# Middle layers: attention over the 192 keys of a half tile, in float32 on 64x64 array tiles, with queries normalised ahead of turning

**Profile.** One profiled execution on the slowest core, in us unless ns is written; L12 is line 12 of the kernel. 1 busy time (PEld: TensorE's weight loads), 2 busy tenths in 40 slices (PEclk: granted clock), 3 DMA queues, 4 the chain that ended last, 5 costly groups with the idle time before them and its releaser, 6 DMA issues. The chain is left out here.

```text
span 2476.9 us, 57692 instructions
## 1 busy us (share of the span) xinstructions
PE 2342.8 (95%) x20630; PEld 2105.6 (85%) x20630; DVE 1950.2 (79%) x5972; ACT 1530.6 (62%) x3567; POOL 1274.5 (51%) x1129
## 2 busy tenths in 40 slices
PE   5999999978999999999989999999879999999998
PEld 4888888877899989989888999999868888888887
DVE  5888888857898998989889999989567655775555
ACT  3777777745778778778677877877556113631111
POOL 2232233226676666667657667667247335743333
PEclk9999999988999999999999999999989999999999
DMA  2111221122233232232323323322343012321111
GB/s 78 32 38 39 72 88 60 32 79 68 74 99 93 78 99 91 80 118 86 111 87 96 93 79 97 93 79 91 101 156 99 31 42 93 104 64 35 35 35 43
DMA packets 223633, 189.84 MB, mean 77 GB/s; under 512 B 22388, under 2 KB 205816, under 8 KB 222328
## 3 DMA queue, kind: packets, MB, share of 16 engines
q1 hardware_dynamic: 204632, 176.52, 22.6%
q10 hardware_dynamic: 18720, 9.64, 1.4%
HBM read 90.60 MB, written 44.04 MB: 54 GB/s over the span
## 5 line engine op out<-in xcount | busy, mean ns | idle before, releaser
L1282 POOL TENSOR_TENSOR b_sb_probs<-b_sb_probs,b_sb_r_sum 128x512 f32<-128x512 f32 x256 | 269.2, 1072 | 332.5 <-DVE b_sb_r_sum L1535 332.5
L2052 POOL TENSOR_TENSOR c_kern_lo<-c_kern,c_kern_hi 128x512 fp32r<-128x512 f32 x128 | 178.8, 1398 | 301.1 <-ACT c_kern_hi L2146 301.1
L1366 ACT ACTIVATE b_sb_probs<-b_sb_probs,b_sb_neg_top,b_sb_r_norm 128x256 f32<-128x256 f32 x512 | 301.0, 590 | 2.1 <-DVE b_sb_neg_top L1502 1.2
L2146 ACT ACTIVATE c_kern_hi<-c_kern 128x512 fp32r<-128x512 f32 x128 | 80.9, 632 | 323.2 <-DVE c_kern L2266 323.2
L43 PE MATMUL psum<-b_sb_fT_lo,b_sb_w_hi 128*128 128x256 f32 x704 | 204.7, 291 | 1.4 <-DVE b_sb_fT_lo L1573 1.4
L43 PE MATMUL psum<-c_kern_lo,c_v_hi 128*128 128x512 f32 x512 | 199.6, 390 | 0.2
L45 PE MATMUL psum<-b_sb_fT_hi,b_sb_w_hi 128*128 128x256 f32 x704 | 199.6, 284 | 0.0
L45 PE MATMUL psum<-c_kern_hi,c_v_hi 128*128 128x512 f32 x512 | 199.5, 390 | 0.0
L44 PE MATMUL psum<-c_kern_hi,c_v_lo 128*128 128x512 f32 x512 | 199.3, 389 | 0.0
L44 PE MATMUL psum<-b_sb_fT_hi,b_sb_w_lo 128*128 128x256 f32 x704 | 199.3, 283 | 0.0
L1494 DVE CUSTOM_DVE_ANT_0 b_sb_probs<-psum,b_sb_mask 128x256 f32<-128x256 f32 x512 | 193.8, 417 | 2.0 <-PE psum L1679 1.6
(11 more groups left out here) (323 smaller groups left out, 8466.3 us busy)
## 6 DMA issues: line engine op xcount, KB each, us to landing
b_sb_kT_hi<-b_sb_kT_hi SPq DMA_DIRECT2D x64, 256.0 KB, 2.7
b_sb_kT_lo<-b_sb_kT_lo SPq DMA_DIRECT2D x64, 256.0 KB, 3.1
b_sb_v_prev<-b_sb_v_now SPq DMA_DIRECT2D x64, 256.0 KB, 2.5
Y<-b_sb_y SPq DMA_DIRECT2D x128, 128.0 KB, 2.4
b_sb_res<-Y SPq DMA_DIRECT2D x64, 128.0 KB, 3.0
b_sb_x_f<-Y SPq DMA_DIRECT2D x128, 64.0 KB, 2.1
b_sb_res_f<-Y SPq DMA_DIRECT2D x64, 128.0 KB, 2.5
U<-c_u_out SPq DMA_DIRECT2D x16, 512.0 KB, 4.6
```

Of the source, the lines that this page charges most:

```text
L1282: pool.tensor_tensor(p, p, r_sum[b][:, 2 * m:2 * m + 2, None].broadcast_to([P, 2, 2 * P]), ALU.mult)\
L1366: ins = act.activation(probs[b][:, n, :], probs[b][:, n, :], ACT.Exp, bias=neg_top[b][:, n:n + 1], scale=r_norm[b][:, h:h + 1], accum_out= ...
L2052: pool.tensor_tensor(kern_lo[i % RING][:], kern[i % RING][:], kern_hi[i % RING][:].bitcast(F32), ALU.subtract)\
L2146: act.activation(kern_hi[i % RING][:], kern[i % RING][:], ACT.Copy).then_inc(hi_ready, 1)
```

**Timings so far.**

| stretch or line | what | figure |
|---|---|---|
| whole span | busy: PE, DVE, ACT, POOL | 2342.8, 1950.2, 1530.6, 1274.5 us |
| 100 to 1800 us | busy: PE, DVE, ACT, POOL | 1619.93, 1463.14, 1257.11, 931.78 us |
| 100 to 1800 us | granted clock of PE | 0.98 |
| L1494, DVE | mask and maximum, 128x256, eight a stage pair | 417 ns each |
| L1502, DVE | negated maximum, 128x2, four | 231 ns each |
| L1485, L1489, DVE | low parts of keys and queries, 128x512 | 682, 677 ns |
| L1528, DVE | turned probabilities to SBUF, 128x512, two | 674 ns each |
| L1366, ACT | exponentials, 128x256, eight | 590 ns each |
| L1268, POOL | keys times inverse norm, 128x512 | 1055 ns |
| L1282, POOL | probabilities times inverse sum, 128x512, four | 1076 ns each |

**Computes.**

```python
def _layer(x, wqkv, qs, ksc, wo, lg, lb, w1, b1, w2, b2):
    q, k, v = jnp.split(shift_token(x) @ wqkv, 3, axis=-1)   # to 8 heads of 64
    q, k = rotary_xpos(l2norm(q) * qs, l2norm(k) * ksc)      # t / max(|t|, 1e-12)
    x = x + local_attention(q * 8, k, v) @ wo
    ...                                                      # layernorm, w1, a * gelu(g), w2
# local_attention: a window of 128 queries sees its own 128 keys and the 128 before
sim = jnp.einsum('bhwid,bhwjd->bhwij', bq, bk)
mask = (i < j) | (i > j + WINDOW) | (j == -1)
attn = jax.nn.softmax(jnp.where(mask, -jnp.finfo(sim.dtype).max, sim), axis=-1)
out = jnp.einsum('bhwij,bhwjd->bhwid', attn, bv)
```

**Modification.**

- Scores: `qT` and `kT` stay in float32, without high and low parts. Each half tile of 64 queries is multiplied with the 192 keys that it can see (one matmul of 64 rows, 64 columns and 192 moving columns in place of half of three of 64 x 128 x 256).
- The queries are multiplied by their inverse norm on POOL before they are turned; the exponential's scale is -1 and the mask's reduction gives the negated maximum, so the small negations are gone. Scores and probabilities have 192 columns a head.
- Probabilities are turned in three blocks of 128 (64 keys of two heads each), not four.
- Values are multiplied on 64x64 tiles, four blocks of keys a head, and alternate between two buffers; two DMAs copy halves to the other half of the partitions. The result goes to two banks (`o0`, `o1`), which are copied out separately.
- All five order lists are rearranged.

```diff
@@ POOL
 def project_q(t, b):
     ...
+    pool.wait_ge(sum_q[b], t + 1)
+    pool.wait_ge(r_ready[0][b], t + 1)
+    pool.tensor_tensor(q, q, r[:, :, None].broadcast_to([P, B_HEADS, B_HD]), ALU.mult).then_inc(qk_ready[b], 1)
@@ ACT
-    ins = act.activation(probs[b][:, n, :], probs[b][:, n, :], ACT.Exp, bias=neg_top[b][:, n:n + 1],
-                         scale=r_norm[b][:, h:h + 1], accum_out=row_sum[b][:, n:n + 1])
+    ins = act.activation(probs[b][:, n // 2, :, n % 2, :], probs[b][:, n // 2, :, n % 2, :], ACT.Exp, bias=neg_top[b][:, n:n + 1],
+                         scale=-1.0, accum_out=row_sum[b][:, n:n + 1])
@@ DVE
-def turn_qk(t, b):
-    ...
-def negate(t, b, m):
-    ...
 def top_of(t, b, m, j):
     n = 2 * m + j
     return dve.tensor_tensor_reduce(
-        out=probs[b][:, n, :], in0=ring.out(t, (f"s{m}", b), 512)[:, j * 256:(j + 1) * 256],
-        in1=mask[:, min(t % NT, 1), :], scale=1.0, scalar=-3.0e38, op0=ALU.add, op1=ALU.max,
-        accum_out=top[b][:, n:n + 1])
+        out=probs[b][:, m, :, j, :],
+        in0=ring.out(t, (f"s{m}", b), 512)[:, j * B_SPAN:(j + 1) * B_SPAN].rearrange("p (i k) -> p i k", i=B_BLOCKS),
+        in1=mask[:, min(t % NT, 1), :].rearrange("p (i k) -> p i k", i=B_BLOCKS), scale=-1.0, scalar=3.0e38, op0=ALU.add, op1=ALU.min,
+        accum_out=neg_top[b][:, n:n + 1])
@@ PE, score
-for w, x, part in ((qT_hi[b], kT_lo[b], 0), (qT_lo[b], kT_hi[b], 1), (qT_hi[b], kT_hi[b], 2)):
+for half, to in ((0, HIGH), (1, LOW)):
+    first = B_HALF * half
     for m in ms:
-        low = 64 * (m % 2)
-        ins = pe.matmul(ring.out(t, (f"s{m}", b), 512)[:, j * 256:(j + 1) * 256],
-                        w[low:low + 64, i, :], x[low:low + 64, i, :],
-                        start=(part == 0), stop=(part == 2))
+        at = (LOW, HIGH)[m % 2]
+        ins = pe.matmul(ring.out(t, (f"s{m}", b), 512)[to, j * B_SPAN:(j + 1) * B_SPAN],
+                        qT[b][at, i, first:first + B_HALF], kT[b][at, i, first:first + B_SPAN],
+                        start=True, stop=True)
@@ PE, turned_p
-for i in range(4):
+for i in range(3):
     ...
@@ PE, values
-pe.wait_ge(v_kept[b], 16 * t)
+pe.wait_ge(v_moved[b], 32 * t + 32)
-for c in range(pairs):
-    for half, v in ((0, v_prev[b]), (1, v_now[b])):
-        for h in (2 * c, 2 * c + 1):
-            low = B_HD * (h % 2)
-            ins = pe.matmul(ring.out(t, ("o", b), 512)[low:low + B_HD, c * P:(c + 1) * P], v[:, h, :],
-                            pT[b][:, 2 * slot_of[h] + half, :], start=(half == 0), stop=(half == 1))
+for q in range(2):
+    for n, (block, cols, queries) in enumerate((
+            (1, slice(3 * B_HALF, 5 * B_HALF), slice(0, P)), (2, slice(B_HALF, 3 * B_HALF), slice(0, P)),
+            (0, slice(5 * B_HALF, 6 * B_HALF), LOW), (3, slice(0, B_HALF), HIGH))):
+        of = (t + block // 2 + 1) % 2
+        for r, m in ((0, 2 * q), (0, 2 * q + 1), (1, 2 * q), (1, 2 * q + 1)):
+            at, to, h = (LOW, HIGH)[r], (LOW, HIGH)[m % 2], 4 * q + 2 * r + m % 2
+            v = (v_own if block % 2 == r else v_far)[b][of]
+            ins = pe.matmul(ring.out(t, (f"o{r}", b), 2 * P)[to, q * P + queries.start:q * P + queries.stop],
+                            v[at, h, :], pT[b][at, m, cols], start=(n == 0), stop=(n == 3))
```

More of the change, by code:

```diff
@@ L33 @@
 B_INNER = B_HEADS * B_HD
+B_HALF = P // 2
+B_SPAN = B_WIN + B_HALF
+B_BLOCKS = B_SPAN // B_HALF
 B_HID = D * 4 * 2 // 3
@@ L915, in layer_b @@
     order = {
[L916 to L944, removed]
@@ L945, in layer_b @@
-        "pool": [("swap", 4, 5), ("scale", 0, 8), ("load_r", 0, 5), ("scale2", 0, 8), ("scale", 1, 8), ("scale2", 1, 8),
-                 ("project_k", 0, 9), ("moments", 0, 7), ("swap", 2, 9), ("swap", 3, 8), ("swap", 0, 10),
-                 ("project_q", 0, 9), ("project_k", 1, 9), ("project_q", 1, 9), ("swap", 1, 10), ("rope", 0, 10)],
+        "act": [("swap_f", 3, 0), ("mid", 3, -1), ("up", 4, -1), ("project_v", 0, 2), ("turn_h", 0, 3),
+               ("project_v", 1, 2), ("up", 5, -1), ("turn_f", 0, 0), ("turn_qk", 0, 2), ("swap_f", 4, 0), ("mid", 4, -1),
+               ("swap", 1, 3), ("swap", 4, -1), ("turn_h", 1, 3), ("mid", 5, -1), ("scores", 0, 2), ("turn_qk", 1, 2),
+               ("scores2", 0, 2), ("up", 0, 0), ("up", 1, 0), ("swap_f", 0, 1), ("scores", 1, 2), ("project_k", 0, 3),
+               ("scores2", 1, 2), ("project_q", 0, 3), ("project_k", 1, 3), ("load", 0, 4), ("swap", 3, 2),
+               ("swap_f", 5, 0), ("swap", 2, 3), ("turn_p2", 0, 2), ("turn_p2", 1, 2), ("mid", 0, 0), ("mid", 1, 0),
+               ("up", 2, 0), ("swap_f", 1, 1), ("swap_f", 2, 1), ("turn_o", 0, 2), ("mid", 2, 0), ("up", 3, 0),
+               ("load", 1, 4), ("swap", 0, 4), ("project_q", 1, 3), ("turn_o", 1, 2)],
@@ new lines, in layer_b @@
+        "pe": [("up", 1, -3), ("scores", 1, -1), ("scores2", 1, -1), ("down", 0, -4), ("project_k", 0, 0),
+              ("turn_p", 0, -1), ("project_q", 0, 0), ("down", 1, -4), ("turn_p2", 0, -1), ("project_k", 1, 0),
+              ("turn_p", 1, -1), ("up", 2, -3), ("turn_p2", 1, -1), ("up", 3, -3), ("values", 0, -1), ("values", 1, -1),
+              ("project_q", 1, 0), ("project_v", 0, 0), ("up", 4, -3), ("turn_h", 0, 1), ("project_v", 1, 0),
+              ("up", 5, -3), ("turn_f", 0, -2), ("bias", 0, 0), ("turn_qk", 0, 0), ("out", 1, -1), ("turn_h", 1, 1),
+              ("scores", 0, 0), ("scores2", 0, 0), ("out", 0, -1), ("turn_qk", 1, 0), ("up", 0, -2)],
@@ new lines, in layer_b @@
+        "dve": [("mid", 2, -2), ("up", 3, -2), ("swap_f", 1, -1), ("sums_q", 1, 1), ("norm", 0, -1), ("turn_o", 1, 0),
+               ("spin_q", 1, 1), ("mid", 3, -2), ("turn_h", 0, 2), ("up", 4, -2), ("turn_f", 0, -1), ("up", 5, -2),
+               ("swap_f", 2, -1), ("out", 1, 0), ("scores", 0, 1), ("turn_h", 1, 2), ("mid", 4, -2), ("mid", 5, -2),
+               ("bias", 0, 1), ("out", 0, 0), ("scores2", 0, 1), ("invert", 0, 1), ("scores", 1, 1), ("up", 0, -1),
+               ("up", 1, -1), ("invert2", 0, 1), ("swap_f", 0, 0), ("scores2", 1, 1), ("turn_p", 0, 1), ("down", 0, -2),
+               ("swap_f", 3, -1), ("invert", 1, 1), ("sums_k", 0, 2), ("spin_k", 0, 2), ("down", 1, -2),
+               ("invert2", 1, 1), ("sums_q", 0, 2), ("spin_q", 0, 2), ("sums_k", 1, 2), ("spin_k", 1, 2),
+               ("turn_p", 1, 1), ("mid", 0, -1), ("moments", 0, 0), ("up", 2, -1), ("mid", 1, -1), ("swap_f", 4, -1),
+               ("swap_f", 5, -1), ("turn_o", 0, 1)],
@@ new lines, in layer_b @@
+        "sp": [("swap_f", 0, 11), ("swap", 4, 9), ("swap_f", 1, 11), ("swap_f", 4, 10), ("out", 1, 11), ("out", 0, 11),
+              ("down", 1, 8), ("swap", 3, 12), ("load_r", 1, 10), ("scores2", 0, 12), ("load_f", 0, 11),
+              ("residual", 0, 12), ("project_v", 0, 12), ("load_r", 0, 10), ("swap", 0, 14), ("swap", 2, 13),
+              ("down", 0, 9), ("swap_f", 2, 11), ("swap_f", 5, 10), ("load_f", 1, 11), ("rope", 0, 14),
+              ("residual", 1, 12), ("project_v", 1, 12), ("swap", 1, 14), ("swap_f", 3, 11), ("scores2", 1, 12)],
@@ L948, in layer_b @@
+        "pool": [("swap", 2, 9), ("swap", 3, 8), ("project_q", 0, 9), ("moments", 0, 7), ("project_k", 1, 9),
+                ("project_q", 1, 9), ("load_r", 0, 6), ("swap", 0, 10), ("rope", 0, 10), ("swap", 1, 10), ("swap", 4, 6),
+                ("scale", 0, 9), ("scale2", 0, 9), ("scale", 1, 9), ("scale2", 1, 9), ("project_k", 0, 10)],
     }
@@ L951, in layer_b @@
     n_in, rest = B_IN, B_FC - 1
[L953 to L958, removed]
     with ExitStack() as ctx:
@@ L1005, in layer_b @@
         r_norm = [sb(f"r_norm{b}", [P, 2 * B_HEADS]) for b in both]
[L1006 to L1013, removed]
+        qT = [sb(f"qT{b}", [P, pairs, P]) for b in both]
+        kT = [sb(f"kT{b}", [P, pairs, 2 * P]) for b in both]
+        v_own = [[sb(f"v_own{b}{k}", [P, B_HEADS, B_HD]) for k in range(2)] for b in both]
+        v_far = [[sb(f"v_far{b}{k}", [P, B_HEADS, B_HD]) for k in range(2)] for b in both]
+        probs = [sb(f"probs{b}", [P, pairs, B_BLOCKS, 2, B_HALF]) for b in both]
         neg_top = [sb(f"neg_top{b}", [P, B_HEADS]) for b in both]
-        pT = [sb(f"pT{b}", [P, 2 * B_HEADS, P]) for b in both]
+        pT = [sb(f"pT{b}", [P, pairs, 3 * P]) for b in both]
         row_sum = [sb(f"row_sum{b}", [P, B_HEADS]) for b in both]
@@ L1041, in layer_b @@
                 "scores": ["s0", "s1"], "scores2": ["s2", "s3"], "turn_p": ["p0", "p1"], "turn_p2": ["p2", "p3"],
-                "values": ["o"], "out": ["wo"]}
+                "values": ["o0", "o1"], "out": ["wo"]}
         jobs.update(turn_f=["f"], up=["w"], down=["y"], bias=["bias"])
@@ L1051, in layer_b @@
             [each(f"{n}_{of}") for of in "qk"] for n in ("sq_ready", "squares_ready", "r_ready"))
[L1052 to L1055, removed]
+        sum_k, sum_q, qk_ready = (each(n) for n in ("sum_k", "sum_q", "qk_ready"))
+        k_moved, v_moved, k_ready = (each(n) for n in ("k_moved", "v_moved", "k_ready"))
```

(88 more changed lines are left out.)

63 lines of the change are left out of this document (21 added, 42 removed).

**Estimate beforehand.** TensorE was taken to bound the middle layers: 2469 us, minus 64 for the attention passes, minus 10 for waits, plus 12 for possible new waits, gives 2407. It predicted 2408 us, range 2376 to 2446.

**After the run.** New time over old: 0.9723, so faster.

The changed kernel took 2401.44 us (median of four runs, 2392.14 to 2403.99) against 2467.82 us before: a ratio of 0.9723, 95% interval 0.9691 to 0.9755. That is 66 us less, about 1 us for each of the 64 attention passes. The profiled execution's span is 2402.2 us, 74.7 less than that of before; the profiled execution of the kernel before took 2478.72 us, 11 over its median, so the two traces lie some 9 us further apart than the medians. One execution in one of the experiments (3740.20 us, at a granted clock of 0.56) is left out of its kernel's median. PE is TensorE, DVE VectorE, ACT ScalarE, POOL GpSimd and SP the engine that starts DMAs.

A forecast was written before the change was run, and what follows sets the result against it.

The forecast's parts named there:

- PE bounds the middle layers, so the sum goes by PE's time: Middle layers, 100 to 1800 us: TensorE busy 1619.93 us, VectorE 1463.14, so savings count by TensorE's time per attention pass.
- Float32 scores and values run on four tiles at once: Attention scores and values: 5.3 us each laid end to end, 1.35 and 1.35 to 1.5 us a pass with four tiles.
- the rival: Float32 64x64 tiles overlap only two at a time: scores and values 2.65 us each, about 2565 us; slower overall given 0.08.
- The three savings, 64 us: TensorE's scores, turns and values: about 0.25 + 0.35 + 0.4 = 1.0 us a pass, 64 us over 64 passes.
- VectorE isn't the limit; its 3 us a pass are worth some 10 us of PE's waits ahead of the values: VectorE loses some 3 us a pass; of some 30 us of PE's waits before the values, 10 us counted as saved.
- 12 us taken back for waits that the new lists may make: SP's extra hop for the values and POOL's longer queries work may make PE wait: 12 us added to the time.
- GpSimd's extra 1055 ns for the queries are off PE's path: POOL's extra 1055 ns for the queries stays off PE's path if the new lists leave slack.

**Why the prediction was right, and where it was right by offsetting errors.**

The kernel became 66 us faster (2467.82 to 2401.44 us, ratio 0.9723, 0.9691 to 0.9755). **The main cause is less time on TensorE in the three attention stages of the middle layers: 68.4 us by the records, 8.4 in the scores, 33.6 in the turns of probabilities, 26.4 in the values.** It shows in the total because a lighter VectorE and rearranged lists kept PE (TensorE) from waiting: with the old lists the same new stages gained only 23 us. The forecast was 2408 us.

- *PE bounds the middle layers, so the sum goes by PE's time.* Right for the kernel before: with PE lighter by about 0.84 us a pass (54 us) in that kernel (a turn of probabilities in four and a values matmul in four left out), it took 2425.17 us, 43 us less; with VectorE lighter alone, 2472.63 us beside 2475.88, 4 us less by the ratio. In the changed kernel it holds only in part: a fourth turn of probabilities put 26 us on PE and cost 12.
- *Float32 scores and values run on four tiles at once.* Right. Scores take 1.46 us a pass where 1.35 was forecast (eight even groups of 162 ns would be 1.30, but the first takes 214 and the last 276 ns to the next stage), values 1.39 at best and 1.52 on average (1.35 to 1.5). Records start in groups of four 7 ns apart, a group every 162 ns. With the scores' matmuls ordered so that the row half stays from one to the next the kernel took 2400.97 us, the same; with the tile kept 2406.35, some 5 us more. So the rival, an overlap of only two tiles and 2565 us, had no hold.
- *The three savings, 64 us.* The sum was good, its terms less so: scores 8.4 us against a forecast 16, turns 33.6 against 26, values 26.4 against 22. The turns of before were priced at 1.58 us a pass from one undisturbed stretch, where their average was 1.72. That the scores' 8 us too little and the turns' 8 too much cancel is luck.
- *VectorE isn't the limit; its 3 us a pass are worth some 10 us of PE's waits ahead of the values.* As a count of those waits it was near: they went from 26.5 to 11.9 us between the two profiles. As a statement of what VectorE's relief is worth it was mis-sized. When about 3 us a pass were given back to VectorE in the changed kernel, in the masks, it took 2446.33 us (ratio 0.9879), 38 us more; placed behind the output and down products they cost 82 us (2481.37). Without the relief more than half of PE's gain would have turned into waits for PSUM banks that VectorE still reads: PE's idle time rose from 43.0 to 77.4 us.
- *12 us taken back for waits that the new lists may make, from the values' second DMA and GpSimd's longer work.* Such waits came, in about that size, but mostly from another engine: 11.6 us in 1100 ahead of the projections, for a PSUM bank that VectorE still reads, and 4.6 us for the second DMA. What the new lists gain the forecast didn't price at all: with the lists of before, the changed stages took 2443.54 us, 45 more, and PE waited 14 to 20 us at each of three places for VectorE. These 45 us and the 38 us above are prices of taking one thing away, not shares of 66 us; they can't be added.
- *GpSimd's extra 1055 ns for the queries are off PE's path.* Held by the medians: with that multiplication cut to 2 columns the kernel took 2402.01 us; the ratio, 0.9695 beside 0.9723, leaves room for a few us.

So 68.4 + 13.8 us less, against 5.9 us of a later start ahead of the middle layers and 1.2 in other stages, give the 75 us between the profiled executions; the medians differ by 66. Of these terms the 68.4 is firm. The 13.8 us of idle time and the 5.9 us are not: the profiled execution of the kernel before was 11 us over its median, and the kernel before with a lighter VectorE has 14 us less idle time in its profile but took only 4 us less.

Not settled: how the relief of VectorE and the lists share the gain, since the kernel before wasn't run with the new lists (they name stages that it doesn't have). Nor is it shown why a lighter VectorE gives nothing under the old lists even when PE is lighter too (2425.10 beside 2425.17 us); its place in them would explain it, but that was only argued.

What did follow from the experiments is a faster kernel: in the changed one PE waited 11.6 us in 1100 for a bank that VectorE still read, and moving a 128x8 clamp of 637 ns from VectorE to GpSimd, four times a step, took that wait to 0.9 us and the time to 2384.73 us (ratio 0.9604, 0.9580 to 0.9628). Of the 637 ns only about 158 are the clamp's own; the rest it stood waiting for GpSimd's running instruction to end.

**What to carry to other kernels.**

Price a change on the busiest engine by the distances between starts, summed over all passes and not over one undisturbed stretch; then ask which engine comes next. Making an engine at 89% lighter beside one at 97% gained 4 us here, and loading it again once the first had got shorter cost 38. Where its work stands in a fixed list matters more than its sum (about 3 us a pass cost 38 us in one place and 82 in another), and a mean length that is four times the shortest one of the same shape, as the clamp's, points to an engine that is held up, not to work. When stages change length in a pipeline with fixed lists, time the new stages under the old lists as well, so that the gain of the stages isn't mistaken for that of the order.

**What the runs showed of the hardware.**

- Float32 matmuls of 64 rows, 64 columns and 192 moving columns run four at a time, 162 ns for a group of four records at a granted clock of 1.00 (two records a matmul), whether the row half alternates (1.50 us a pass on average) or not (1.50), and almost as well when a tile is named twice running (1.54). Matmuls to different tiles don't keep the program's order there: the last record of the sixth of eight starts fifteenth of sixteen, in all 128 stages.
- A VectorE clamp of 128x8 in SBUF took 153 to 161 ns when GpSimd was idle at its start (27 of 120 in the changed kernel, 600 to 1650 us); each of the other 93 ended 23 to 29 ns behind the GpSimd instruction during which it began, after up to 1109 ns. Its mean was 370 ns in the kernel before, 628 in the changed one, 620 with GpSimd's extra multiplication cut away and 364 with the old lists: it follows how the lists put the two engines beside each other, not how busy GpSimd is (699.47, 766.46, 714.63 and 730.35 of 1050 us).
- Subtractions of two 128x256 SBUF tiles on VectorE went from 567 to 714 ns on average between the two kernels (555 with the old lists); the 5 in the changed kernel that begin with GpSimd idle took 406 to 417. The Trainium skill, "SBUF — State Buffer", section "Summary: rules for kernel authors", says that of a VectorE operation with two SBUF inputs and a GpSimd operation that reads SBUF the second to start waits until the first ends. The longer means agree with that; no run here tests it alone.
